# Smaller last-layer chunks at both ends, row writes between operand loads, and x transposed by VectorE

## The edit

Four things change. (1) The last layer is done in chunks of 4, 4, 8, 8, 4, 2 and 2 groups, and the network in chunks of 4, 4, 8, 8, 4 and 4; the work of the last group but one chunk of two stands ahead of the last group's `gram`. (2) The rows of group k+1 are written between the third and the fourth operand load of group k. (3) x is loaded as two tiles of 128 partitions with 256 elements each, and VectorE transposes it in blocks of 32 by 32 straight into `hx`; TensorE's transposes of x and ScalarE's copies of them into `hx` go, and the copies into `xblk` become four instead of eight. (4) The samples within a group are put in another order by the index list, and the operands of `main` and the copy to `h_sb` are read or written by pieces to match. The gathers are still of 128 rows.

```diff
-                if k > 0 and k + 1 < NK:
-                    write_rows(sp, k + 1)
                 sp.wait_ge(s_x[k % NX], written(k))
...
                 for n, (first, step) in enumerate(SHIFTS):
+                    if n == 3 and 0 < k < NK - 1:
+                        write_rows(sp, k + 1)
                     sp.dma_start(op[:, k % NO, n, :], plane(k, first, step)).then_inc(s_op[k % NO][n], 16)
...
-                sp.dma_start(xh[:, k % NO, :], xs_d[k, 0:F, :].rearrange("f (h c) -> f h c", h=2)).then_inc(s_xh[k % NO], 16)
+                for b in range(2):
+                    sp.dma_start(xg[:, k % NO, b, :], lanes_x(k, b)).then_inc(s_xg[k % NO], 16)
...
+                dve.wait_ge(s_xg[k % NO], 32 * (k // NO + 1))
+                if k >= 2:
+                    dve.wait_ge(s_pg, NF * (k - 1))
+                for b in range(2):
+                    last = nc.vector.transpose(hx[:, k % 2, :, HID + b * XB:HID + (b + 1) * XB],
+                                               xg[:, k % NO, b, :].rearrange("p (t c) -> p t c", c=XB))
+                last.then_inc(s_xt, 1)
-                if k == 6:
+                if k == 2:
...
-                copy(h_sb[:, :], bank_H[k % 2][:, :]).then_inc(s_h, 1)
+                copy(h_sb[:, :].rearrange("p (t g d) -> p g t d", t=TH, g=G4),
+                     bank_H[k % 2][:, :].rearrange("p (g t d) -> p g t d", t=TH, g=G4)).then_inc(s_h, 1)
...
-                src = bank_X[:, 0:TH * XH].rearrange("p (t f h) -> p t f h", t=TH, h=2)
-                for h in range(2):
-                    tiles = slice(h * TH, (h + 1) * TH)
-                    copy(hx[:, k % 2, tiles, HID:HXW], src[:, :, :, h])
-                    for g in range(G4):
-                        part = slice(g * D, (g + 1) * D)
-                        last = copy(xblk[part, k % 2, tiles, g, :], src[part, :, :, h])
+                for g in range(G4):
+                    part = slice(g * D, (g + 1) * D)
+                    last = copy(xblk[part, k % 2, :, g, :], hx[part, k % 2, :, HID:HXW])
...
-            def transpose_x(k):
-                pe.wait_ge(s_xh[k % NO], 16 * (k // NO + 1))
-                if k > 0:
-                    pe.wait_ge(s_xc, k)
-                for t in range(TH):
-                    last = nc.tensor.transpose(bank_X[:, t * XH:(t + 1) * XH], xh[:, k % NO, t * P:(t + 1) * P], ident_f[0:XH, 0:XH])
-                last.then_inc(s_xt, 1)
...
+                    zh = z[:, n, :].rearrange("p (g h c) -> p h g c", g=G4, h=2)
                     for h in range(2):
-                        last = matmul(bank_H[k % 2][64 * h:64 * h + HID, :], w1s[:, n, :], z[:, n, h * HALF:(h + 1) * HALF],
+                        last = matmul(bank_H[k % 2][64 * h:64 * h + HID, :], w1s[:, n, :], zh[:, h, :, :],
                                       first=n == 0, last=n == NP - 1)
...
                 if k < NK:
-                    transpose_x(k)
                     main(k, (3, 4))
+                else:
+                    behind(NK)
                 if k > 0:
                     gram(k - 1, 0)
                     gram(k - 1, 1)
...
                     gram(k - 1, 2)
-                behind(k)
+                if k < NK:
+                    behind(k)
             behind(NK + 1)
...
-CONV2_AT = [
-    [(9, 0, 5), (10, 5, 10), (11, 10, 15), (12, 15, 20)],
-    [(17, 0, 5), (18, 5, 10), (19, 10, 15), (20, 15, 20)],
-    [(25, 0, 10), (26, 10, 20)],
-    [(29, 0, 20)],
-    [(33, 0, 20)],
-]
-CONV2_ENDS = [12, 20, 26, 29, 33]
-FINAL1_AT = [13, 21, 27, 30, 33]
-MLP1_AT = [14, 22, 27, 30, 33]
-MLP2_AT = [15, 23, 28, 31, 33]
+PAIRS = [(0, 4), (4, 8), (8, 16), (16, 24), (24, 28), (28, 30), (30, 32)]
+TOPS = [(0, 4), (4, 8), (8, 16), (16, 24), (24, 28), (28, 32)]
+CONV2_AT = [[(5, 0, 20)], [(9, 0, 20)], [(17, 0, 10), (18, 10, 20)], [(25, 0, 10), (26, 10, 20)], [(29, 0, 20)], [(32, 0, 20)],
+            [(33, 0, 20)]]
+CONV2_ENDS = [at[-1][0] for at in CONV2_AT]
+FINAL1_AT = [6, 10, 19, 27, 30, 32, 33]
+MLP1_AT = [6, 10, 19, 27, 30, 33]
+MLP2_AT = [7, 11, 20, 28, 31, 33]
...
-    field, sample = (flat // granule) % fields, flat % granule
+    field = (flat // granule) % fields
+    sample = np.arange(granule).reshape(-1, 4).T.reshape(-1)[flat % granule]
```

More of the change, by code:

```diff
@@ L35, in build @@
     PL = len(SHIFTS)
-    XH = 2 * F
+    XB = 32
     HXW = HID + F
@@ L45, in build, with conv2_count, mlp_count @@
     RING = 16
-    CHUNKS = [(0, 8), (8, 16), (16, 24), (24, 28), (28, 32)]
-    NM = 2 + MC1 + MC2 + 1
+    NM = MC1 + MC2 + 1
+    def conv2_count(c):
+        return 2 * c + NM * sum(b <= PAIRS[c][0] for a, b in TOPS)
+    def mlp_count(c):
+        return 2 * sum(b <= TOPS[c][1] for a, b in PAIRS) + NM * c
     NG, NX, NO = 4, 4, 2
@@ L88, in build @@
         op = sb("op", [ROWS, NO, PL, COLS])
-        xh = sb("xh", [XH, NO, HALF])
+        xg = sb("xg", [P, NO, 2, COLS // G4])
         z = sb("z", [ROWS, NP, COLS])
         h_sb = sb("h_sb", [P, HALF])
-        hx = sb("hx", [P, 2, TILES, HXW])
+        hx = sb("hx", [P, 2, TILES, HID + 2 * XB])
         xblk = sb("xblk", [P, 2, TILES, G4, F])
@@ L105, in build @@
         bank_T = pb("bank_T")
-        bank_X = pb("bank_X")
         bank_G = [pb("bank_G0"), pb("bank_G1")]
@@ L122, in build @@
         s_op = [[sem(f"s_op{n}_{i}") for i in range(PL)] for n in range(NO)]
-        s_xh = [sem(f"s_xh{n}") for n in range(NO)]
+        s_xg = [sem(f"s_xg{n}") for n in range(NO)]
         s_z = sem("s_z")
@@ L138, in in_chunk, with in_top @@
         def in_chunk(c):
-            a, b = CHUNKS[c]
-            return (a % RING) * G, (b - a) * G
+            a, b = PAIRS[c]
+            top = max(a0 for a0, b0 in TOPS if a0 <= a)
+            return (a % RING) * G, (b - a) * G, a * G, (a - top) * G
+        def in_top(c):
+            a, b = TOPS[c]
+            return a * G, (b - a) * G
         def write_rows(engine, k):
@@ L171, in plane, with lanes_x @@
                 return bass.AP(xs_d.tensor, (k * XROWS + first) * COLS, [[COLS, F], [step * COLS, BLOCKS], [1, COLS]])
+            def lanes_x(k, b):
+                return bass.AP(xs_d.tensor, (k * XROWS + b * XB) * COLS, [[COLS // G4, G4], [COLS, XB], [1, COLS // G4]])
             for k in range(NK):
@@ L184, in _ @@
                     sp.wait_ge(s_xt, k - NO + 1)
-                sp.dma_start(xh[:, k % NO, :], xs_d[k, 0:F, :].rearrange("f (h c) -> f h c", h=2)).then_inc(s_xh[k % NO], 16)
+                for b in range(2):
+                    sp.dma_start(xg[:, k % NO, b, :], lanes_x(k, b)).then_inc(s_xg[k % NO], 16)
                 if k == 0:
                     write_rows(sp, 1)
-            sp.wait_ge(s_fc, NM * len(CHUNKS))
+            sp.wait_ge(s_fc, 2 * len(PAIRS) + NM * len(TOPS))
             sp.dma_start(out.rearrange("b o -> o b"), y_sb).then_inc(s_out, 16)
@@ L270, in copy_pg @@
                     if j == 0:
-                        for c, (a, b) in enumerate(CHUNKS):
+                        for c, (a, b) in enumerate(PAIRS):
                             if a <= k - RING < b:
-                                act.wait_ge(s_fin, NM * c + 2)
+                                act.wait_ge(s_fin, conv2_count(c) + 2)
                     src = bank_G[(NF * k + j) % 2][:, 0:(t1 - t0) * G4 * F].rearrange("p (s f) -> p f s", f=F)
@@ L280, in copy_pg, with finished @@
                     last.then_inc(s_pgc, 1)
-            def finished(c, n):
-                act.wait_ge(s_fin, NM * c + n + 1)
+            def finished(n):
+                act.wait_ge(s_fin, n + 1)
                 return bank_C[n % 2]
             def end_conv2(c):
-                at, n = in_chunk(c)
-                copy(c2_sb[:, 0:n], finished(c, 0)[0:K2, 0:n]).then_inc(s_fc, 1)
+                _, n, _, place = in_chunk(c)
+                copy(c2_sb[:, place:place + n], finished(conv2_count(c))[0:K2, 0:n]).then_inc(s_fc, 1)
             def end_final1(c):
-                at, n = in_chunk(c)
-                col = CHUNKS[c][0] * G
-                b = finished(c, 1)
+                _, n, col, _ = in_chunk(c)
+                b = finished(conv2_count(c) + 1)
                 copy(f1_sb[0:FIN1, col:col + n // 2], b[0:FIN1, 0:n // 2])
@@ L297, in end_mlp1 @@
             def end_mlp1(c):
-                at, n = in_chunk(c)
+                col, n = in_top(c)
                 if c == 0:
@@ L301, in end_mlp1 @@
                 for m in range(MC1):
-                    nc.scalar.activation(r1[:, m, 0:n], finished(c, 2 + m)[:, 0:n], ACT.Relu, bias=bt1_sb[:, m:m + 1]).then_inc(s_fc, 1)
+                    nc.scalar.activation(r1[:, m, 0:n], finished(mlp_count(c) + m)[:, 0:n], ACT.Relu, bias=bt1_sb[:, m:m + 1]).then_inc(s_fc, 1)
             def end_mlp2(c):
-                at, n = in_chunk(c)
-                col = CHUNKS[c][0] * G
+                col, n = in_top(c)
                 for m in range(MC2):
```

(69 more changed lines are left out.)

## The program it belongs to

```python
e = jnp.stack([tbl_0[ids[:, 0]], ..., tbl_38[ids[:, 38]]], axis=1)      # (1024, 39, 32)
conv1 = einsum('bid,bjd,ijk->bkd', e, e, W1.reshape(39, 39, 128))
hidden1, final1 = conv1[:, :64, :], conv1[:, 64:, :]
conv2 = einsum('bid,bjd,ijk->bkd', e, hidden1, W2.reshape(39, 64, 128))
z = sum(concatenate([final1, conv2], axis=1), axis=2)                   # over the 32
h = maximum(concatenate([z, dense_ctx], axis=1) @ W_top1 + b_top1, 0.0)
h = maximum(h @ W_top2 + b_top2, 0.0)
return h @ W_top3
```

## The kernel as it stood

| what | value |
|---|---|
| median of three runs | 501.45 us (500.46 to 501.55) |
| the profiled execution, its own time | 499.06 us |
| its span in the profile | 497.3 us |
| busy PE / DVE / ACT / POOL | 420.2 / 292.0 / 286.3 / 314.5 us |
| mean granted TensorE clock | 0.955 |
| load of `xh`, 32 times | 156.0 KB each |
| load of `op`, 160 times | 468.0 KB each |

### Its profile

The page is one execution under the profiler, slowest core; times in us unless marked ns, Lnnn a source line. Parts: engine busy times, 40 slices in busy tenths (PEclk is TensorE's granted clock), DMA queues, the critical chain, the costliest instruction groups (busy, mean ns, idle before and its releaser), DMA issues.

```text
span 497.3 us, 7057 instructions
## 1 busy us (share of the span) xinstructions
PE 420.2 (85%) x2304; PEld 220.9 (44%) x2304; DVE 292.0 (59%) x454; ACT 286.3 (58%) x915; POOL 314.5 (63%) x324
## 2 busy tenths in 40 slices
PE   0043578798778899899999999999999999999967
PEld 0001133343333255455554545555546555565556
DVE  3342537666677777667666767857666865756000
ACT  1002066658545577566776666677677664667742
POOL 4777777777777777777777777777777774000000
PEclk9998599979988899999999999999999999999979
DMA  8573778888788898888888888888788887760000
GB/s 241 116 201 85 189 205 249 218 230 239 208 211 233 225 257 225 229 233 241 226 223 244 227 238 246 242 229 238 230 241 225 256 230 216 243 221 3 0 1 0
DMA packets 43931, 99.64 MB, mean 200 GB/s; under 512 B 9803, under 2 KB 21973, under 8 KB 43766
## 3 DMA queue, kind: packets, MB, share of 16 engines
q1 hardware_dynamic: 32002, 90.37, 61.6%
q0 software_dynamic: 10240, 5.26, 8.3%
q10 hardware_dynamic: 1652, 3.56, 2.6%
HBM read 90.76 MB, written 8.39 MB: 199 GB/s over the span
## 4 chain that ended last, share of the span: by engine, by line
POOL 47%; PE 28%; issue 15%; DMA 4%; ACT 3%; SPq 1%; DVE 0%; ACTq 0%
POOL gath L160 47%; PE bank_H L336 12%; PE bank_C L336 10%; PE bank_G L336 5%; DMA xh<-xs_d 2%; DMA gath<-in_table,ids_sb 1%; PE bank_T L343 1%; ACT gq L235 1%; ACT pq L235 1%; SPq L182 1%; DMA base_sb<-in_base 1%; PE bank_X L351 1%; ACT xblk L235 0%; ACT top L235 0%; ACT hx L235 0%
## 5 line engine op out<-in xcount | busy, mean ns | idle before, releaser
L160 POOL DMA_INDIRECT gath<-in_table,ids_sb x320 | 314.3, 982 | 102.2 <-issue 97.2
L212 DVE TENSOR_TENSOR z<-op 117x512 f32<-117x512 f32 x448 | 281.7, 695 | 156.5 <-issue 102.1
L336 PE MATMUL bank_H<-z,w1s 117*64 117x512 f32 x896 | 230.4, 638 | 62.6 <-DVE z L212 62.1
L336 PEld LDWEIGHTS bank_H<-z,w1s 117*64 117x64 f32 x896 | 56.5, 141 | 166.2 <-issue 102.8
L336 PEld LDWEIGHTS bank_G<-xblk,hx 128*103 128x103 f32 x512 | 68.7, 171 | 51.8 <-issue 34.9
L235 ACT ACTIVATE hx<-bank_T 128x512 f32<-128x512 f32 x32 | 19.3, 602 | 118.1 <-PE bank_T L343 108.3
L336 PE MATMUL bank_G<-xblk,hx 128*103 128x156 f32 x512 | 85.2, 310 | 0.9 <-ACT hx L235 0.7
L235 ACT ACTIVATE gq<-bank_G 39x156 f32<-39x156 f32 (+5 forms) x288 | 80.3, 279 | 3.3
L235 ACT ACTIVATE xblk<-bank_X 32x156 f32<-32x156 f32 x256 | 74.3, 290 | 2.2
L235 ACT ACTIVATE pq<-bank_G 64x240 f32<-64x240 f32 (+1 forms) x192 | 64.5, 336 | 6.6 <-PE bank_G L336 2.5
L336 PE MATMUL bank_C<-pq,w2f 128*128 128x256 f32 (+1 forms) x200 | 38.5, 350 | 2.4 <-ACT gq L235 2.4
(11 more groups left out here) (19 smaller groups left out, 70.2 us busy)
## 6 DMA issues: line engine op xcount, KB each, us to landing
op<-xs_d SPq DMA_DIRECT2D x160, 468.0 KB
gath<-in_table,ids_sb POOLq DMA_INDIRECT x320
xh<-xs_d SPq DMA_DIRECT2D x32, 156.0 KB
xs_d<-gath SPq DMA_DIRECT2D x32, 140.0 KB
xs_d<-gath SPq DMA_DIRECT2D x32, 100.0 KB
w2f<-in_w ACTq DMA_DIRECT2D x1, 1280.0 KB, 8.9
wt_sb<-in_wt ACTq DMA_DIRECT2D x1, 512.0 KB, 11.5
xs_d<-gath SPq DMA_DIRECT2D x32, 15.0 KB
```

The costliest lines, as they stand in the source:

```text
L160: pool.indirect_dma_start(out=gath[:, k % NG, j, :], out_offset=None, in_=table, in_offset=bass.IndirectOffsetOnAxis(ap=ids_sb[:, k, j:j + ...
L212: nc.vector.tensor_tensor(z[:, n, cols], op[:, k % NO, a, cols], op[:, k % NO, b, cols], ALU.mult).then_inc(s_z, 1)
L336: return nc.tensor.matmul(dst, lhsT, rhs, start=first, stop=last)
```

## On the chip

Slower: a run takes 6.9% more time than it did.

The changed kernel takes 536.44 us (median), the kernel before 501.5 us: a ratio of 1.0691, with a 95% interval of 1.0661 to 1.0721. It is 35 us slower, where 13 us less was forecast. The profiled execution took 535.39 us and its span is 533.6 us. Ratios and intervals in this document leave out the executions that ran in a slower state of the chip, so they differ a little from the ratios of the medians.

What follows compares the result with a forecast made beforehand. The prediction took TensorE as the limit from about 200 us on, waiting for data before that. Its terms summed as 501.45 - 6 - 7.5 - 5 + 5 = 488 us, with a range of 477 to 500.

Steps and rivals of the forecast that it cites:

- TensorE is the limit from about 200 us on: Late kernel: TensorE claimed busy 98.97 of 100 us, against 89.62 of 100 us between 100 and 200 us, waiting for data.
- sentence on the slower side: Late x, waiting ScalarE copies and a larger x load lose 0.6 us a group, tail 5 us: 506 us; slower chance 0.14.
- 6 us from writing the next rows between the loads: Operand loads: three of five no longer stand behind the next group's rows, gaining about 6 us once.
- 7.5 us from the transposes of x: Last 16 groups: transposes of x leave TensorE, 0.475 us each, where no idle time hides them, gaining 7.5 us.
- 5 us from the earlier last layer: First eight groups: their last layer moves into early TensorE idle time, 10.4 us between 100 and 200 us; half counted, 5 us.
- the three gains: Whole kernel: 6 us from the rows' write, 7.5 us from x's transposes and 5 us from the earlier last layer.
- 5 us lost by the split end: Kernel end: half the columns load the same weights twice and ScalarE's copy of the last gram waits, costing 5 us.

## Review

### Why the prediction was wrong

The forecast was 488 us; the kernel took 536.44 us. The main cause was not among its terms: **the access pattern of the new load of x.** It was two transfers whose source counts four lanes outermost. With only this load cut into four transfers that count 32 rows outermost, with the same bytes and the same 1 KB pieces, the kernel took 508.34 us: 28.1 of the 35 us by the medians, 26 us by the ratios to the kernel before (1.0691 and 1.0167). Added to the kernel before, with nobody reading it, the old form of the load took the time from 499.99 to 554.28 us. So the harm needs nobody who waits for x. That run also moves 8% more bytes, and no run adds these bytes as four transfers; the changed kernel and the one with x in four transfers move the same bytes.

The profile of the changed kernel shows a DMA share of 0.2 to 0.3 for 2 to 3 us twice between 250 and 280 us, once a group, and a mean share of 0.78 between 200 and 300 us that rises to 0.89 with the load in four transfers. The trace does not name the engine of a packet. That the load holds few engines is read from the packets in flight: no more than 4 for 97% of the time in the four-lane form and at most 8, but up to 18 with four transfers. The runs show the cost of the access pattern; the number of engines is argued, and the number of transfers and the partitions that each one writes changed along with it.

The Trainium skill, "DMA: Bandwidth & Descriptors", section "Why a DMA increments its semaphore by 16 and not by 1", says that a transfer is spread over the largest number of engines, up to 16, that divides the slowest dimension of both its sides. By that rule, as an estimate, the four-lane load gets four engines and the one in four transfers 16. The packets in flight (8 against 18 at most) and the two times (536.44 against 508.34 us) fit it.

Step by step:

- **"TensorE is the limit from about 200 us on."** TensorE was busy 98.97 of 100 us between 300 and 400 us, but the feed was hardly faster. GpSimd's gathers, which the change leaves as they are, ran one behind the other until 416.9 us without a wait, 12.9 us a group, and TensorE's 420.2 us of work are 13.1 us a group on average. The chain of waits of the kernel before runs through the gathers until 312.6 us. So little of what TensorE saves could shorten the kernel before that point. The forecast weighed TensorE's busy time alone, and met the new x load only in its sentence on the slower side, as a larger load that might cost part of 0.6 us a group (506 us in all). The load's price was 26 to 28 us over 32 groups, 0.8 to 0.9 us a group.
- **6 us from writing the next rows between the loads.** In the kernel before this alone took 499.62 us against 500.56 us, a ratio of 0.9978 (0.9943 to 1.0013): nothing that can be measured. The wait that the chain showed, loads behind the next group's gather, was not worth its length. The forecast also misread it: the five loads are issued one after another from 321.30 us on, 1.5 us behind the landing of the gather, and 324.67 us is the issue of the last of them. After the change the chain accused the write again, with 44% of the span, and putting the write back alone left the kernel at 541.57 us.
- **7.5 us from the transposes of x, and 5 us from the earlier last layer.** The kernel with x in four transfers and with the last four groups again one chunk behind the last `gram` has both, and the write between the loads as well. It took 499.45 us against 499.99 us, a ratio of 0.9936 (0.9891 to 0.9981): 1 to 5 us, where the three gains were forecast at 18.5 us together. The early part went as forecast: TensorE's busy time rose from 36.35 to 41.23 us between 50 and 100 us, and from 89.62 to 93.51 us between 100 and 200 us. Then it was given back: between 200 and 400 us TensorE was idle for 20.8 us, where it had been idle for 4.5 us. The trace has two readings of this, and no run parts them. The gathers set the pace for longer: the chain stays on them until 368.6 us instead of 312.6, and TensorE's work, now 413.0 us or 12.9 us a group, is no longer more than their 13.0. And x comes late: for 14.6 of the 20.8 us TensorE waits at `gram` for ScalarE's copies, which stand behind the copies of x and VectorE's transposes; the kernel before has no such wait there. The forecast's own way to a slower kernel named the second. No run made the gathers faster or x earlier, so the cause stays open.
- **5 us lost by the split end** (the last four groups in two chunks of two, one of them ahead of the last `gram`). The direction and the reason were right and the size was not: with x in four transfers the kernel took 499.45 us with the old end and 508.34 us with the split one, so it cost 8.9 us by the medians (12 by the ratios 0.9936 and 1.0167). In the profiles of the kernel with the old end and the changed kernel, 5.3 us of it are the early chunk ahead of the last `gram`, for which the weights are loaded a second time, as forecast: the half-wide `conv2` took 4.58 us for 64 columns, where 128 columns took 4.63 us at the same clock in the kernel before. The other 3.9 us come behind it, and there the forecast missed the clock: the last `conv2` ran at the lower level and took 8.77 us instead of 4.58 us.

The Trainium skill, "TensorE: Matmul & The Clock Gate", section "LDWEIGHTS (loading the stationary operand)", says that a weight load takes a time set by its columns and not by its rows, columns / 1.2 in ns, 107 ns for 128. At the upper clock the trace fits: 4.58 us over 40 passes is 114 ns a pass with 64 columns streaming, and 4.63 us is 116 ns with 128. At the lower level it does not: 8.77 us is 219 ns a pass with the same weights, so the measured time hangs on the clock as well.

### What to carry to other kernels

Before pricing a new transfer by its bytes, look at what its access pattern counts outermost on both sides: 256 KB a group that counted four lanes outermost cost 26 to 28 us more than the same bytes cut by rows. A chain of waits names the wait that ended last, not its cause. A mean DMA share that falls while TensorE waits for data is the better clue, while a drop alone is no proof: the kernel before also had drops to 0.2 in its DMA share, in a stretch in which TensorE was busy 49.96 of 50 us. Before counting what a busy engine saves, look at how fast its feed comes: here the gathers took 12.9 us a group and TensorE 13.1. Cutting a last chunk in half does not pay where a pass of half the columns takes as long: here it cost about 9 us.

### What the runs showed of the hardware

- Adding an unread load of 256 KB a group, whose source counts four lanes outermost, cost 54.3 us over 32 groups, 1.7 us a group (499.99 to 554.28 us). The bytes moved rose from 99.64 MB to 108.03 MB, by 8%, and the time by 11%.
- VectorE's transpose of 128 by 256 numbers in blocks of 32 by 32 took 422 ns on average, less than the 695 ns of a product of 117 by 512 numbers.
- 40 passes of `conv2` with 64 columns took 4.58 us at the upper clock level and 8.77 us at the lower one, after a stretch in which TensorE was busy 4.67 of 8 us.
